# Window attention followed by a gated depthwise convolution: the turned maxima placed from ScalarE's queue, and another loop order in the diagonal matmuls

## The chip, the core and the metric

The kernel runs on one core of a Trainium2 chip. The metric is the device time of one execution in microseconds, the median of several runs. Five engines work side by side, each through its own list of instructions: TensorE (PE in the profile; its weight loads are PEld), VectorE (DVE), ScalarE (ACT), GpSimd (POOL) and SyncE (SP), which here only issues transfers. They wait for each other by semaphores. A transfer (DMA) is issued by an engine on that engine's queue and counts up a semaphore when it has landed.

## The reference

A 1x1 convolution with batch norm turns 48 channels into 96. These are three branches of 32 channels, each with self-attention in windows of 2x2, 4x4 and 8x8 pixels (8 heads of 2 channels, queries used as keys, values apart). A second 1x1 convolution brings the result back to 48 channels. Then a small gate is computed from the image's mean, and with it a depthwise 3x3 convolution, of which a mask keeps 4 taps, with weights of its own for each image and channel.

```python
# per branch: t = windows of the rolled projection; q, v of 2 channels per head
attn = softmax(einsum('nhic,nhjc->nhij', q, q))
out = einsum('nhij,nhjc->nhic', attn, v)
...
x = einsum('oc,bchw->bohw', w_out, concat(outs)) + b_out
t = relu(batchnorm(x.mean(axis=(2, 3)) @ w1.T))
wt = (t @ w2.T + b2).reshape(b * 48, 1, 3, 3) * MASK      # taps (0,0) (0,1) (0,2) (1,0)
out = depthwise_conv(x.reshape(1, b * 48, 48, 48), wt, padding=1) + bias
```

The batch is 8, the image 48 x 48, all in float32.

## The kernel before

The work is one hand-written program per engine. The input lies in 6 bands of 8 pixel rows; a band has 384 pixels for each of 8 images and is cut into 3 minis of 128 pixels. First `br1` (windows of 16 pixels, scores for 32 columns at a time, `NS` = 4 steps per mini) goes over its 6 bands, then `br2` (windows of 64 pixels, `NS` = 8 steps). The branch with 2x2 windows (names ending in 0) is computed beside them. So there are 36 minis, and a `slot` on each engine does the work of one mini and part of the next.

For one mini, PE first computes the scores (`first_pass`, L560, through the matmul at L547), DVE takes each row's maximum (L1065) and splits its negative into two bfloat16 parts (`hilo`). PE turns them (`turn_max`, L538), ScalarE copies the turned maxima into `mt` (`copy_max`, L807 to L813), and SP places `mt` as rows 126 and 127 of the tile `right` (`place_max`, L367 to L370). With these rows in place the second pass over the same scores (`second_pass`, L562, waits for `max_placed`) gives scores minus maximum; ScalarE takes the exponential (L833), and PE multiplies with the values (`weighted_v`, L583). The copy for the next mini stands in the middle of a mini's slot, in step 2 of 4 for `br1` and step 4 of 8 for `br2`; on ScalarE the remaining exponentials of the slot come behind it. `mt` is one tile, so the next `copy_max` waits until the previous transfer has landed.

SP's list is in program order: per band `write_parts` (six transfers at L365, after POOL's `split`), then three times `place_max` for the next mini and `load_ring` (nine transfers, L377 and L382, after the mini's last second pass).

The end of the program is one stage after another: the last normalization, the second 1x1 convolution (L705, L713), the gate (L719 to L1181) and the depthwise convolution. Of its 384 rows (image and channel), tile 0 of 128 rows is computed on DVE (L1188, L1192). Tiles 1 and 2 are computed on PE (L730 to L742), as matmuls with diagonal 32 x 32 weights `diag_w` on float32 data: row group `g` (32 partitions of input), column group `q` (32 partitions of output, a strip of 6 image rows, 288 columns) and tap `a`. One block `i` of four is 4 x 4 x 4 = 64 such products, all four taps added up in PSUM; the trace has 512 matmuls for the 256 products, two each. Block `i` writes the PSUM banks `4 * (i % 2) + g`. ScalarE moves each bank out with the bias (L871, waits for `conv_psum`), SP and at the very end ScalarE store the strips (L433, L877), and SP stores DVE's rows (L439).

Of the kernel before, what the change touches and what calls it, by code (L numbers as in the profile page):

```python
# [30 lines left out]
P = 128  # L31
# [5 lines left out]
MINIS = TOK // P  # L37
# [7 lines left out]
MAXROW = P - 2  # L45
# [7 lines left out]
CELL_ROWS = 6  # L53
# [3 lines left out]
TAPS = 4  # L57
TAP_AT = [(0, 0), (0, 1), (0, 2), (1, 0)]
# [65 lines left out]
def mini_after(f, after, k, wp):  # L124

    if wp + 1 < MINIS:
        return f, k, wp + 1
    return *band_after(f, after, k), 0
# [97 lines left out]
def attention_conv(nc, xw, w_in, bn, w_out, vec, w1t, bn1, w2t, b2t, cst, perm1_d, perm2_d, pat, out):  # L226
    br1 = Branch(1, 32, 1)
    br2 = Branch(2, 64, 0, before=br1)
    br1.perm_d, br2.perm_d = perm1_d, perm2_d
    with ExitStack() as ctx:  # L230
# [13 lines left out]
        for f in (br1, br2):  # L244
# [35 lines left out]
        right = [sb(f"right_{i}", [P, B * P * HEADS], BF16) for i in range(MINIS)]  # L280
# [3 lines left out]
        mt = sb("mt", [P, P], BF16)  # L284
# [29 lines left out]
        s = Signals(sem)  # L314
# [5 lines left out]
        diag_ready, conv_psum, conv_out, conv_step, tap_step, stored = (  # L320
            sem(n) for n in ("diag_ready", "conv_psum", "conv_out", "conv_step", "tap_step", "stored"))
# [15 lines left out]
        @block.sync  # L337
        def _(sp):
            sp.dma_start(xband[:, :, 0:br1.load_rows, :], xw[:, :, br1.first_row:br1.first_row + br1.load_rows, :])\
                .then_inc(s.x_loaded, 16)  # L340
            for dst, src in FIRST_CONSTS:
                sp.dma_start(dst, src).then_inc(first_in, 16)
            for dst, src in CONSTS:
                sp.dma_start(dst, src).then_inc(const_in, 16)

            def load_x0(k):
                sp.dma_start(xband0[:, :, :, :], xw[:, :, bass.ds(k * ROWS + 1, ROWS), :]).then_inc(s0.x_loaded, 16)


            def load_x(f, k):  # L350
                sp.dma_start(xband[:, :, 0:f.load_rows, :],
                             xw[:, :, bass.ds(k * ROWS + f.first_row, f.load_rows), :]).then_inc(s.x_loaded, 16)

            def write_parts(f, k):

                sp.wait_ge(s.split_done, f.band0 + k + 1)
                for dram, at, count, first, step in (
                        (f.left_d, 0, 3, 0, 0), (f.left_d, 3, 2, 1, 0), (f.left_d, 5, 1, 2, 0),
                        (f.right_d, 0, 3, 0, 1), (f.right_d, 3, 2, 0, 1), (f.right_d, 5, 1, 0, 1)):
                    if step:  # L360
                        src = parts[:, first:first + count, :]
                    else:
                        src = parts[:, first:first + 1, :].to_broadcast([P, count, TOK])
                    dst = dram[bass.ds(k, 1), :, at:at + count, :].rearrange("k p s t -> p (k s) t")
                    sp.dma_start(dst, src).then_inc(s.scr_written, 16)  # L365

            def place_max(f, k, wp):  # L367

                sp.wait_ge(s.mt_copied, f.mini0 + MINIS * k + wp + 1)
                sp.dma_start(right[wp][MAXROW:P, :].rearrange("o (x t) -> o x t", t=P), mt[:, :]).then_inc(s.max_placed, 16)  # L370

            def load_ring(f, k, wp):
                rows = QROWS
                t0 = wp * P
                parts_of = "k (b hc) s t -> (k hc s) b t"
                src = f.left_d[bass.ds(k, 1)].rearrange(parts_of, b=B)
                sp.dma_start(left[wp][0:rows, :, :], src[:, :, t0:t0 + P]).then_inc(ring_loaded[wp], 16)  # L377
                src = f.right_d[bass.ds(k, 1)].rearrange(parts_of, b=B)
                per = rows // HEADS
                for h in range(HEADS):  # L380
                    r = slice(h * per, (h + 1) * per)
                    sp.dma_start(right[wp][r, h * B * P:(h + 1) * B * P].rearrange("p (b t) -> p b t", b=B),  # L382
                                 src[r, :, t0:t0 + P]).then_inc(ring_loaded[wp], 16)


            load_x0(0)
            write_parts(br1, 0)
            sp.wait_ge(s.scr_written, 16 * SPLIT)
            sp.wait_ge(s.right_zeroed, MINIS)
            for wp in range(MINIS):  # L390
                load_ring(br1, 0, wp)
                if wp == 0:
                    sp.wait_ge(s.projv_done, 1)
                    load_x(br1, 1)
            place_max(br1, 0, 0)

            for f, after in ((br1, br2), (br2, None)):
                def body(k):
                    f1, k1 = band_after(f, after, k)
                    f2, k2 = band_after_next(f, after, k)  # L400
                    if f is br1 and not is_first(k):

                        sp.wait_ge(s0.proj_done, 2 * k)
                        load_x0(k)
                    if f1 is not None:
                        write_parts(f1, k1)
                    for wp in range(MINIS):
                        fm, km, wpm = mini_after(f, after, k, wp)
                        if fm is not None:
                            place_max(fm, km, wpm)  # L410
                        if f1 is None:
                            continue
                        if wp == 0:
                            sp.wait_ge(s.scr_written, 16 * SPLIT * (f1.band0 + k1 + 1))

                        sp.wait_ge(s.t_done, f.steps(MINIS * k + wp + 1))
                        load_ring(f1, k1, wp)
                        if wp == 1 and f2 is not None:

                            sp.wait_ge(s.projv_done, f1.band0 + k1 + 1)  # L420
                            load_x(f2, k2)

                over_bands(body)


            def store_quarter(i, q):

                t, d = QUADS[4 * i][0:2]
                sp.wait_ge(conv_step, 4 * i + 4)
                src = quads[t - 1][32 * q:32 * q + 32, d, :, :]  # L430
                at = (4 * d + q) * CELL
                dst = rows[t].rearrange("(g i) n -> i g n", i=32)[:, :, at:at + CELL]
                sp.dma_start(dst, src).then_inc(stored, 16)  # L433

            def store_rows(i):

                r0, r1 = ROW_STORES[i]
                sp.wait_ge(conv_out, i + 1)
                sp.dma_start(rows[0][:, r0 * WD:r1 * WD], res0[:, r0:r1, :].rearrange("p r c -> p (r c)")).then_inc(stored, 16)  # L439

            sp.wait_ge(s0.proj_done, 2 * BANDS)
            sp.dma_start(w2_sb, w2t).then_inc(w2_in, 16)

            for i in range(4):
                if i == 3:
                    store_rows(0)
                for q in range(4 if i < 3 else 2):
                    store_quarter(i, q)
            store_rows(1)

            sp.wait_ge(stored, 16 * (16 + len(ROW_STORES)))
# [3 lines left out]
        def _(pe):  # L455
# [238 lines left out]
            for g in range(4):  # L694
                at = TILES * TAPS * RED + 2 * g
                mm = pe.matmul(ps[:, MISC_B, at:at + 2], spread[:, g, :, :].rearrange("p q m -> p (q m)"), vec_sb[:, 1, 1:3],
                               start=True, stop=True, skip_group_check=True)
# [20 lines left out]
            for t in range(TILES):  # L718
                mm = pe.matmul(ps[0:96, MISC_A, 0:1], w1_sb[:, t, :], pooled[:, t:t + 1], start=(t == 0), stop=(t == TILES - 1))  # L719
# [10 lines left out]
            for i in range(4):  # L730
                t, d = QUADS[4 * i][0:2]
                if i >= 2:
                    pe.wait_ge(conv_step, 4 * (i - 1))
                for g in range(4):
                    for a, (dr, dc) in enumerate(TAP_AT):
                        for q in range(4):
                            r = (4 * d + q) * CELL_ROWS + dr
                            pr = slice(32 * g, 32 * g + 32)
                            mm = pe.matmul(ps[32 * q:32 * q + 32, 4 * (i % 2) + g, 0:CELL], diag_w[pr, t - 1, a, :],  # L739
                                           x1[t][pr, r:r + CELL_ROWS, dc:dc + WD], start=(a == 0), stop=(a == TAPS - 1),  # L740
                                           skip_group_check=True)
                    mm.then_inc(conv_psum, 1)  # L742


        @block.scalar
        def _(act):
# [60 lines left out]
            def copy_max(f, k, wp):  # L807

                m = f.mini0 + MINIS * k + wp
                act.wait_ge(s.mt_done, m + 1)  # L810

                need(act, s.max_placed, 16 * m)
                act.activation(mt[:, :], ps[:, MISC_B, 0:P // 2].bitcast(BF16), ACT.Copy).then_inc(s.mt_copied, 1)  # L813

            ready_q(br1, 0)
            ready_v(br1, 0)
# [56 lines left out]
            t, d = QUADS[-1][0:2]  # L873
# [415 lines left out]
```

## Time and profile before

| | |
|---|---|
| Time, median of 3 runs | 505.44 us (503.4 to 507.73) |
| The profiled execution's own time | 505.29 us |
| Its span, first to last instruction | 503.5 us |
| PE busy | 380.3 us |
| DVE busy | 302.8 us |
| ACT busy | 223.1 us |
| POOL busy | 129.1 us |
[...]

The span is what the profile explains; the time has 1.8 us more around it. A busy share is an average over the whole program, and what a change is worth is decided in the stage that it touches, so the rows below are taken from single stages: the depthwise convolution at the end, and the path of the maxima in the attention. "issue" in a row is idle time in which the engine waited for nothing that the profile shows.

### The profile page before, as it was taken

The numbers are of one execution on the slowest core, as the hardware profiler recorded it, in microseconds if no ns is written. First come the engines' busy times: TensorE is split into PE (matmuls) and PEld (weight loads), VectorE is DVE, ScalarE is ACT, GpSimd is POOL, SyncE is SP. The second block draws the span as 40 slices with busy tenths as digits, with TensorE's granted clock in tenths as the row PEclk, the third lists the DMA queues.
The fourth block names the chain that finished last, engine by engine and source line by source line (L and its number), as shares of the span: only waits on it lengthen the run. The fifth ranks groups of instructions, "written<-read, shape, count | busy, mean of one in ns | idle before, by whom it ended". The sixth has DMA issues, their size and how long they took to land.

```text
span 503.5 us, 19239 instructions
## 1 busy us (share of the span) xinstructions
PE 380.3 (76%) x8578; PEld 216.3 (43%) x8578; DVE 302.8 (60%) x449; ACT 223.1 (44%) x488; POOL 129.1 (26%) x111
## 2 busy tenths in 40 slices
PE   2046787686877788798876887878788787996995
PEld 0013545454554554443532443434343344543662
DVE  3963357768967779878577566865667661204400
ACT  2105644546546454343543565564645654142221
POOL 7942144352445414635402002020020000000000
PEclk9999988899989978867987899999999998898555
DMA  7373462455635536233143234334342101000225
GB/s 211 114 135 115 109 181 65 101 162 114 176 72 121 164 87 184 64 82 107 35 90 84 79 90 129 69 87 130 92 129 67 37 15 42 0 1 0 49 56 181
DMA packets 90350, 48.15 MB, mean 96 GB/s; under 512 B 66396, under 2 KB 88124, under 8 KB 90268
## 3 DMA queue, kind: packets, MB, share of 16 engines
q1 hardware_dynamic: 89980, 46.63, 36.1%
q8 instruction: 68, 1.11, 0.9%
q10 hardware_dynamic: 288, 0.30, 0.2%
q14 instruction: 14, 0.11, 0.1%
HBM read 28.02 MB, written 17.69 MB: 91 GB/s over the span
## 4 chain that ended last, share of the span: by engine, by line
PE 45%; DVE 22%; issue 9%; ACT 8%; SPq 6%; DMA 5%; POOL 4%; ACTq 0%; POOLq 0%
PE ps L547 10%; DVE mx L1065 9%; PE ps L583 9%; PE ps L739 7%; ACT prob L833 6%; PE ps L463 4%; PE ps L604 4%; SPq L365 3%; PE ps L705 3%; DVE rden L1088 3%; SPq L382 2%; PE ps L713 2%; PE ps L529 2%; DMA right<-mt 2%; PE ps L496 2%
## 5 line engine op out<-in xcount | busy, mean ns | idle before, releaser
L1065 DVE TENSOR_REDUCE mx<-ps 128x8 f32<-128x512 f32 (+1 forms) x216 | 140.3, 686 | 112.2 <-PE ps L547 111.3
L547 PE MATMUL ps<-right,left 126*32 126x256 bf16 (+3 forms) x1728 | 148.4, 343 | 57.9 <-ACT prob L833 17.5
L833 ACT ACTIVATE prob<-ps 128x512 f32<-128x512 f32 x216 | 125.1, 596 | 108.7 <-PE ps L547 105.3
L547 PEld LDWEIGHTS ps<-right,left 126*32 126x32 bf16 (+3 forms) x1728 | 56.5, 106 | 131.1 <-ACT prob L833 39.9
L583 PE MATMUL ps<-prob,vmz 128*24 128x32 f32 (+1 forms) x4608 | 72.8, 216 | 21.3 <-ACT prob L833 12.6
L583 PEld LDWEIGHTS ps<-prob,vmz 128*24 128x24 f32 x4608 | 62.5, 108 | 41.8 <-issue 20.0
L463 PE MATMUL ps<-xband,w_in_sb 96*32 96x192 f32 (+1 forms) x480 | 38.0, 431 | 11.2 <-DMA bn_sb<-in_bn 7.1
L934 POOL TENSOR_TENSOR parts<-yq,ones 128x384 bf16<-128x384 f32 x12 | 13.5, 1123 | 125.8 <-ACT yq L754 119.0
L911 POOL TENSOR_TENSOR e<-yq 128x1536 f32<-128x1536 f32 x6 | 19.7, 3290 | 71.9 <-ACT yq L754 71.9
L796 ACT ACTIVATE vmz<-ps 32x128 f32<-32x128 f32 (+1 forms) x108 | 32.5, 301 | 10.5 <-POOL vmz L896 9.6
L1088 DVE RECIPROCAL rden<-ps 128x384 f32<-128x384 f32 x12 | 30.6, 2548 | 10.9 <-PE ps L604 10.9
L739 PE MATMUL ps<-right,prob 32*32 32x288 f32 x512 | 35.1, 681 | 1.5 <-DVE prob L1181 1.5
L604 PE MATMUL ps<-oev,perm 128*32 128x96 f32 (+1 forms) x960 | 29.0, 270 | 3.9 <-issue 2.9
L917 POOL TENSOR_TENSOR pv<-e,yv 128x1536 f32<-128x1536 f32 x6 | 20.7, 3451 | 40.0 <-ACT e L769 40.0
L754 ACT ACTIVATE yv<-ps,shift,inv 128x384 f32<-128x384 f32 x18 | 12.1, 672 | 35.2 <-PE ps L463 35.2
L739 PEld LDWEIGHTS ps<-right,prob 32*32 32x32 f32 x512 | 20.6, 162 | 15.2 <-issue 14.3
L604 PEld LDWEIGHTS ps<-oev,perm 128*32 128x32 f32 x960 | 22.8, 112 | 9.4 <-issue 7.8
L754 ACT ACTIVATE yq<-ps,shift,inv 128x384 f32<-128x384 f32 x18 | 12.1, 672 | 32.2 <-PE ps L463 30.2
L496 PE MATMUL ps<-e,cst_sb 128*128 128x384 f32 x48 | 23.8, 582 | 1.5 <-DVE e L1036 1.3
L463 PEld LDWEIGHTS ps<-xband,w_in_sb 96*32 96x32 f32 x480 | 14.7, 125 | 21.8 <-issue 7.4
L529 PE MATMUL ps<-cst_sb,yv 128*128 128x128 f32 x72 | 19.8, 360 | 4.4 <-ACT yv L754 2.2
L871 ACT ACTIVATE omap<-ps,derived 128x288 f32<-128x288 f32 x16 | 8.0, 501 | 31.8 <-PE ps L739 31.8
(88 smaller groups left out, 344.4 us busy)
## 6 DMA issues: line engine op xcount, KB each, us to landing
xband<-in_xw SPq DMA_DIRECT2D x12, 624.0 KB, 5.2
left<-left_d SPq DMA_DIRECT2D x36, 192.0 KB
right<-right_d SPq DMA_DIRECT2D x288, 24.0 KB
xband<-in_xw SPq DMA_DIRECT2D x6, 702.0 KB, 5.7
left_d<-parts SPq DMA_DIRECT2D x12, 288.0 KB
right_d<-parts SPq DMA_DIRECT2D x12, 288.0 KB
left_d<-parts SPq DMA_DIRECT2D x12, 192.0 KB
right_d<-parts SPq DMA_DIRECT2D x12, 192.0 KB
```

The costliest lines, as they stand in the source:

```text
L463: mm = pe.matmul(ps[32 * g:32 * g + 32, dst_bank, at:at + count], weights, view(g), start=(at == 0), stop=True, skip_group_check=True)
L496: pe.matmul(ps[:, SCORE0_BANKS[i % 2], 0:TOK], pair, e0[:, i, :, :].rearrange("p j w -> p (j w)"), start=True, stop=True).then_inc(s0.scor ...
L529: pe.matmul(ps[:, MISC_B, 0:P], yv[:, wp * P:(wp + 1) * P], ident, start=True, stop=True)\
L547: mm = pe.matmul(ps[n * w:n * w + n, bank, t * HEADS * n:(t + 1) * HEADS * n], left[wp][0:rows, b, n * w:n * w + n], right_view(f, wp)[0:r ...
L583: mm = pe.matmul(ps[32 * bl:32 * bl + PVROWS, PV_BANK, quad * P + kq * n:quad * P + (kq + 1) * n], vmz[wp][:, at:at + PVROWS], prob[:, b / ...
L604: mm = pe.matmul(view[32 * g:32 * g + 32, :, w, :], f.perm[:, which, w, kpar, :], oev[:, :, quad, kq * n:(kq + 1) * n], start=(kpar == 0), ...
L739: mm = pe.matmul(ps[32 * q:32 * q + 32, 4 * (i % 2) + g, 0:CELL], diag_w[pr, t - 1, a, :], x1[t][pr, r:r + CELL_ROWS, dc:dc + WD], start=( ...
L754: return act.activation(dst, ps[:, bank, 0:TOK], ACT.Identity, bias=shift[:, j:j + 1], scale=inv[:, j:j + 1])
L796: last = act.activation(dst, src, ACT.Copy)
L833: act.activation(prob[:, step, :], ps[:, T_BANK + step % 2, :], ACT.Exp).then_inc(s.exp_done, 1)
L1065: dve.tensor_reduce(mx[:, step * BANK // n:(step + 1) * BANK // n], ps[:, S_BANK + step % 2, :].rearrange("p (x n) -> p x n", n=n), AX.X, ...
L1088: dve.reciprocal(rden[:, :], ps[:, DEN_BANK, 0:TOK]).then_inc(s.rden_done, 1)
```

## The change

Two edits that have nothing to do with each other.

The transfer of `mt` into `right` goes from SP's list to ScalarE's, directly behind the copy that fills `mt`; ScalarE first waits for its own copy. SP's `place_max` and its calls go. In the diagonal matmuls the loop over the row groups `g` goes from outermost to innermost, so that four matmuls in a row use four row groups, and the signals for the four banks of a block all come with the last tap of the last strip.

```diff
-            def place_max(f, k, wp):
-                sp.wait_ge(s.mt_copied, f.mini0 + MINIS * k + wp + 1)
-                sp.dma_start(right[wp][MAXROW:P, :].rearrange("o (x t) -> o x t", t=P), mt[:, :]).then_inc(s.max_placed, 16)
...
-            place_max(br1, 0, 0)
...
                     for wp in range(MINIS):
-                        fm, km, wpm = mini_after(f, after, k, wp)
-                        if fm is not None:
-                            place_max(fm, km, wpm)
...
-                for g in range(4):
-                    for a, (dr, dc) in enumerate(TAP_AT):
-                        for q in range(4):
-                            r = (4 * d + q) * CELL_ROWS + dr
+                for a, (dr, dc) in enumerate(TAP_AT):
+                    for q in range(4):
+                        r = (4 * d + q) * CELL_ROWS + dr
+                        for g in range(4):
                             pr = slice(32 * g, 32 * g + 32)
                             mm = pe.matmul(ps[32 * q:32 * q + 32, 4 * (i % 2) + g, 0:CELL], diag_w[pr, t - 1, a, :],
                                            x1[t][pr, r:r + CELL_ROWS, dc:dc + WD], start=(a == 0), stop=(a == TAPS - 1),
                                            skip_group_check=True)
-                    mm.then_inc(conv_psum, 1)
+                            if (a, q) == (TAPS - 1, 3):
+                                mm.then_inc(conv_psum, 1)
...
                 act.activation(mt[:, :], ps[:, MISC_B, 0:P // 2].bitcast(BF16), ACT.Copy).then_inc(s.mt_copied, 1)
+                act.wait_ge(s.mt_copied, m + 1)
+                act.dma_start(right[wp][MAXROW:P, :].rearrange("o (x t) -> o x t", t=P), mt[:, :]).then_inc(s.max_placed, 16)
```

ScalarE's list in the second mini of the program (slot `br1`, band 0, mini 1), before; `prob` is the exponential, `vmz` the spread values, `mt` the copy of the maxima:

```order
L833 ACTIVATE prob<-ps 128x512 [waits t_done]
L796 ACTIVATE vmz<-ps 32x32x2x2 [waits vmz_zeroed,vt_done]
L796 ACTIVATE vmz<-ps 32x32x2x2 x3
L833 ACTIVATE prob<-ps 128x512 [waits t_done]
L813 ACTIVATE mt<-ps 128x128 [waits max_placed,mt_done]
L833 ACTIVATE prob<-ps 128x512 [waits t_done]
L754 ACTIVATE yv<-ps,shift,inv 128x384 [waits vt_done,projv_done]
```

and the same place after the change (line numbers are lower by 5 to 9, since SP's part got shorter):

```order
L827 ACTIVATE prob<-ps 128x512 [waits t_done]
L788 ACTIVATE vmz<-ps 32x32x2x2 [waits vmz_zeroed,vt_done]
L788 ACTIVATE vmz<-ps 32x32x2x2 x3
L827 ACTIVATE prob<-ps 128x512 [waits t_done]
L805 ACTIVATE mt<-ps 128x128 [waits max_placed,mt_done]
L807 DMA right<-mt 2x64x128 [waits mt_copied]
L827 ACTIVATE prob<-ps 128x512 [waits t_done]
L746 ACTIVATE yv<-ps,shift,inv 128x384 [waits vt_done,projv_done]
```

One transfer has come in between the copy and the slot's last exponential; this happens 36 times.

SP's list at the first two bands of `br1`, before, from the writing of a band's split parts (`left_d`, `right_d`) on:

```order
L365 DMA right_d<-parts 128x768
L365 DMA right_d<-parts 128x384
L370 DMA right<-mt 2x64x128
L377 DMA left<-left_d 96x8x128
L382 DMA right<-right_d 12x8x128 x8
L370 DMA right<-mt 2x64x128
L377 DMA left<-left_d 96x8x128
L382 DMA right<-right_d 12x8x128 x8
```

and after:

```order
L365 DMA right_d<-parts 128x768
L365 DMA right_d<-parts 128x384
L372 DMA left<-left_d 96x8x128
L377 DMA right<-right_d 12x8x128 x8
L372 DMA left<-left_d 96x8x128
L377 DMA right<-right_d 12x8x128 x8
```

SP no longer stops for the maxima. The 256 diagonal products read alike in such a list before and after (same form, same number); their new order is that of the loops in the diff.

## Rows read from the trace of the kernel before

**Rows 1.** The page's first part: busy time, share of the span, instructions.
```profile
span 503.5 us, 19239 instructions
PE 380.3 (76%) x8578; PEld 216.3 (43%) x8578; DVE 302.8 (60%) x449; ACT 223.1 (44%) x488; POOL 129.1 (26%) x111
```

**Rows 2.** Chain that ended last, in time: start us, us, what.
```profile
187.80 3.95 DMA right<-mt
...
344.20 3.17 DMA right<-mt
...
375.46 3.16 DMA right<-mt
...
462.22 35.14 PE ps L739 x512
```

**Rows 3.** L739 alone: window, its length, busy us (instructions in it), clock, DMA.
```profile
core 0: us, PE busy (x) PEld busy (x), PEclk, DMA share, GB/s
462.20:462.65 0.45, 0.43 (x4) 0.21 (x8) 0.50 0.00 0
...
463.61:464.09 0.48, 0.48 (x8) 0.22 (x4) 0.50 0.00 0
464.09:464.57 0.48, 0.48 (x12) 0.25 (x12) 0.50 0.00 0
464.57:465.05 0.48, 0.48 (x16) 0.25 (x8) 0.50 0.00 0
...
474.36:482.67 8.31, 8.31 (x136) 5.21 (x128) 0.50 0.31 73
```

**Rows 4.** L739's own instructions: duration in ns (min/median/max), starts.
```profile
L739 PE MATMUL ps<-right,prob x512: 653/682/684, 462.2 to 496.7; 32*32 32x288 f32 x171
```

**Rows 5.** Same columns as rows 3, all engines: the stages at the end.
```profile
431.42:434.83 3.41, 3.29 (x4) 1.51 (x5) 0.07 (x1) 0.27 (x1) 0.00 (x0) 0.50 0.00 0
434.83:462.14 27.31, 23.49 (x99) 11.81 (x97) 2.46 (x11) 10.49 (x30) 0.00 (x0) 1.00 0.00 1
462.14:503.50 41.36, 35.12 (x512) 20.57 (x512) 9.31 (x5) 8.02 (x16) 0.00 (x0) 0.50 0.31 87
```

**Rows 6.** Instructions brought to PE (page, queues) and PE's timeline around three stops.
```profile
q8 instruction: 68, 1.11, 0.9%
...
136.85 0.41 PE L583 MATMUL ps<-prob,vmz 128*24 128x32 f32 x26 [0.16 <-issue]
...
140.78 0.77 PE L604 MATMUL ps<-oev,perm 128*32 128x96 f32 x26 [1.26 <-issue]
...
145.39 0.26 PE L583 MATMUL ps<-prob,vmz 128*24 128x32 f32 x7 [0.88 <-issue]
```

**Rows 7.** Timeline of the end: ScalarE's last move, the last stores.
```profile
497.38 0.50 ACT L871 ACTIVATE omap<-ps,derived 128x288 f32<-128x288 f32 x1 [1.48 <-PE ps L739]
497.91 0.87 ACTq L877 DMA_DIRECT2D out<-omap  x2
...
498.74 0.62 SPq L439 DMA_DIRECT2D out<-omap  x1
```

**Rows 8.** Same columns as rows 5: two stretches with stores, the last column GB/s.
```profile
492.00:493.00 1.00, 1.00 (x25) 0.64 (x12) 0.00 (x0) 0.00 (x0) 0.00 (x0) 0.50 1.04 279
493.00:494.50 1.50, 1.50 (x32) 0.84 (x28) 0.00 (x0) 0.50 (x1) 0.00 (x0) 0.50 1.02 372
```

**Rows 9.** The tile mt: its copy and its transfer (ns), and who waited for it.
```profile
L813 ACT ACTIVATE mt<-ps x36: 271/277/279, 33.2 to 412.7; 128x128 bf16<-128x128 bf16 x36
L370 SPq DMA_DIRECT2D right<-mt x36: 510/532/647, 35.6 to 413.0; - x36
...
  PE ps L547: 7.9, 6
```

**Rows 10.** Waits from 34 to 50 us, then PE's timeline: start, us, what, [idle before].
```profile
PE ps L547 <- DMA right<-mt: 4.1, 2, 3.1
...
54.34 0.62 PE L547 MATMUL ps<-right,left 126*32 126x256 bf16 x16 [1.54 <-DMA right<-right_d]
```

**Rows 11.** Timeline, two slots of br1: a slot's last exponential, PE's weighted values.
```profile
43.71 0.60 ACT L833 ACTIVATE prob<-ps 128x512 f32<-128x512 f32 x1
44.36 0.71 PE L583 MATMUL ps<-prob,vmz 128*24 128x32 f32 x62 [0.26 <-ACT prob L833]
...
209.47 0.60 ACT L833 ACTIVATE prob<-ps 128x512 f32<-128x512 f32 x1
210.19 1.07 PE L583 MATMUL ps<-prob,vmz 128*24 128x32 f32 x64
```

**Rows 12.** Timeline of ScalarE in a slot of br2: the copy and what follows.
```profile
382.90 0.27 ACT L813 ACTIVATE mt<-ps 128x128 bf16<-128x128 bf16 x1
384.09 1.08 ACT L833 ACTIVATE prob<-ps 128x512 f32<-128x512 f32 x2 [0.92 <-PE ps L547]
```

## Prediction, made before the changed kernel ran

> **What bounds the kernel now.** I read the page first: PE is the busiest engine, 380.3 of 503.5 us [rows 1]. Then the chain that ended last, in order of time, to see where the two edits lie on it. The diagonal matmuls are its longest piece, 35.14 us at one stretch, with nothing beside them that could take their place; the transfer of the maxima appears three times, with 3.95, 3.17 and 3.16 us [rows 2]. So the loop order acts on a stretch that sets the end microsecond for microsecond, and the queue acts on some 10 us at most.
>
> The windows over L739 show how the 512 matmuls run. In the first 0.48 us only four run at once, one per column group; the counts of 8 that follow are four that end and four that start. From 464.09 on, 12 and then 16 are counted per 0.48 us, so four to eight start: a second row group has begun while the first still has matmuls to come. In the steady part one block of 128 matmuls takes 8.31 us [rows 3]. One matmul occupies its 32 x 32 tile for 0.48 us, and 512 x 0.48 / 35.12 gives 7.0 running on average, where the array has 16 tiles. The reader is to see two things: two row groups run together without lengthening the 0.48 us, and there is no third one, since the list offers all 32 matmuls of a row group before those of the next.
>
> **The change, part by part.**
>
> *Loop order.* Nothing is added or removed, 512 matmuls as before. With `g` innermost the list offers four row groups within every strip, so all 16 tiles find work. Then a block is 8 rounds of 0.48 us and the stage 32 rounds, 15.4 us. [...]
>
> A second limit lies close. PE's instructions come in portions: 17,156 matmuls and weight loads over 68 packets are 252 each, and PE's unexplained stops at 136.85, 140.78 and 145.39 end 3.93 and 4.61 us apart, a portion apiece [rows 6]. The stage has 1024 instructions, four portions: 15.7 to 18.4 us if all four must be brought, 11.8 us for three if one is held already because PE waited just before. The stage before the change needed one portion per 8.31 us and so never saw this. I take 16.0 us, the matmuls' 15.8 with 0.2 for supply; 11.8 and 18.4 are the bounds. Term: 16.0 - 35.1 = **-19.1 us**.
>
> [...]
>
> *Signals at the block's end.* ScalarE now finds four banks at once, 4 x 0.50 = 2.0 us per block. For blocks 0 to 2 the next block's matmuls (3.9 us, other banks) hide that; if a block took under 2.0 us, they would not. Behind the last matmul one move of 0.50 becomes four [rows 7]: **+1.5 us**, at least 1.0 if they overlap a little.
>
> *Stores.* From the end of the last move (497.88) to the span's end is 5.6 us, for four strips and half of DVE's rows [rows 7]. That stays, if the earlier stores are through. They now come every 3.9 instead of 8.3 us. Four strips (590 KB) take 2.1 us at 279 GB/s, half of the rows (590 KB) 1.6 us at 372 GB/s [rows 8]; after block 2, both must pass, 3.7 us, before block 3's strips, which come 3.9 us later. So 0, with +1 as the upper bound.
>
> *Queue of the maxima.* SP loses 36 issues of 0.53 us [rows 9]; ScalarE gains them behind the copy, with a wait for its own copy. What the trace doesn't have is this issue on ScalarE; the nearest rows are SP's 0.53 and ScalarE's two stores, 0.87 together [rows 7]. I take 0.6 with the wait. What is queued behind it is the slot's remaining exponentials, and PE's weighted values wait for them. In `br2` ScalarE idles 0.92 us there [rows 12], so 0.6 is hidden. In `br1` it is not: in nine of the 18 slots, from that at 43.71 to that at 209.47, the last exponential ends within 0.15 us of L583's start (44.31 against 44.36, 210.07 against 210.19) [rows 11]. Upper bound: 9 x 0.6 = +5.4 us.
>
> The gain: PE waited 7.9 us in six places for the maxima [rows 9]. Of that, 4.1 us lie at the start [rows 10], where PE then stands 1.54 us for the ring (the transfer `right<-right_d`) at 54.34; coming there sooner only lengthens that wait. So 3.8 us at most are to be had, where SP came late or the transfer queued behind others of SP. Later slots of `br1` likewise end in waits that would swallow a delay. Between -3.8 and +5.4 I take **0**: several of the nine delayed places run into those same waits, so that loss and gain shrink together.
>
> **Sum.** -19.1 + 1.5 + 0 + 0 = -17.6 us. The profiled execution's own time is 505.29 us (span 503.5 and 1.8 around it), 0.15 under the median; so 505.29 - 17.6 = **487.7 us**.
>
> **The rivals.**
>
> *The clock rises.* [...] Chance 0.20.
> [...]
>
> *Fewer tiles overlap.* Today's overlap is 7.0 of a possible 8 in two row groups; four groups may do worse, from a limit that two never met. At ten running, 512 x 0.48 / 10 = 24.6 us: -10.5 + 1.5, 496.3 us. For it speaks that no row shows three groups at once; against it, that the second cost nothing. Chance 0.13.
> [...]
>
> *ScalarE's issue is on the path.* All nine delays count and nothing is gained: 487.7 + 5.4 = 493.1 us. For it: the exponentials' margins; against it: the waits behind them. Chance 0.10.
>
> *The order does nothing.* If PE's own queue already picks tiles freely, only the moves change: 505.29 + 1.5 = 506.8 us. Against it: 7.0 of 16. Chance 0.04.
>
> *Slower.* If matmuls that share a column group can't overlap when they stand next to each other, four run at a time, as at the stage's start: 61.4 us, +26.3 + 1.5, 533 us. It decides from where fewer than 7.0 run on average. Against it: the second row group shares its column groups with the first today. Chance 0.03.
>
> **How the numbers follow.** The forecast as summed has 0.50, the clock's rise 0.20, fewer tiles 0.13, ScalarE 0.10, no effect 0.04, slower 0.03. The predicted time is the forecast's, 487.7 us. The range reaches down past the clock's case with a little of the maxima's gain, and up to ScalarE's case: 483.5 to 493.5; left out are fewer tiles, no effect and slower, 0.20 together. A measurement of this kernel can tell about 1% (5 us) from no change. Faster by more than that: 0.50 + 0.20 + 0.13 + 0.10 = 0.93; within 1%: 0.04; slower: 0.03.
>
> **What would show it.** In the changed profile the diagonal matmuls' windows should count 32 per 0.48 us (16 ending, 16 starting) and their piece of the chain should be about 16 us; stops named "issue" of a microsecond or more inside it would show the supply. The granted clock there tells the first rival. Four moves of 0.50 us should follow the last matmul, and 5.6 us of stores. For the maxima: L583's wait for the exponential should grow in `br1`, PE's wait for `right<-mt` should fall from 7.9 us, and the time at which the last stage begins should stay within 2 us of 462.2. The forecast is wrong if that start moves by 4 us or more, or if the stage takes over 20 us.

## The result, and the profile after

| | before | after |
|---|---|---|
| Time, median | 504.47 us (4 runs, 503.4 to 507.73) | 485.07 us (4 runs, 484.21 to 486.42) |
| Ratio | | 0.9607, 95% interval 0.9555 to 0.966 |
| The profiled execution's own time, span | 505.29, 503.5 us | 484.21, 482.0 us |
| Stage of the diagonal matmuls | 35.14 us [rows 2] | 15.9 us |
| Mean granted TensorE clock | 0.891 | 0.934 |

The change brought 19.4 us, within the range and 2.6 us below the 487.7 us forecast. The chain of work that ended last, from the weights to the end (start us, us, what):

```profile
458.30 0.43 DVE prob L1175
...
458.87 9.59 PE ps L730 x312
468.46 0.93 issue
469.38 3.06 PE ps L730 x109
472.44 1.51 issue
473.95 0.81 PE ps L730 x19
474.76 1.66 ACT omap L865 x4
```

L730 is the matmul's line now. One piece of 35.14 us has become three with two stops between, from 458.87 to the first move at 474.76: 15.9 us. Behind it four moves take 1.66 us. The windows over L730 alone show what is in these pieces (window, its length, PE busy (instructions in it), weight loads, clock, DMA share, GB/s):

```profile
460.00:462.00 2.00, 2.00 (x82) 1.40 (x66) 0.50 0.00 0
462.00:464.00 2.00, 2.00 (x97) 1.81 (x72) 0.80 0.03 8
464.00:466.00 2.00, 2.00 (x119) 2.00 (x102) 1.00 0.00 1
466.00:468.00 2.00, 2.00 (x114) 1.92 (x95) 1.00 0.95 221
468.00:470.00 2.00, 1.07 (x55) 0.51 (x35) 1.00 0.87 200
470.00:472.00 2.00, 2.00 (x109) 1.66 (x94) 1.00 0.69 185
472.00:474.00 2.00, 0.49 (x27) 0.05 (x11) 1.00 0.57 127
```

At 460 to 462 us 66 of the 82 start in the window and 16 were running before it: 33 per us, which is 16 at a time with 0.48 us each. That is the forecast's picture. Then it ends: the granted clock goes from 0.50 to 1.00 between 462 and 464 us, a matmul's own duration falls from 682 ns, as before [rows 4], to 401 (medians up to 462 and from 464 us on), and PE stops twice for nothing that the profile shows. Before, the clock stayed at 0.50 through all of the stage [rows 5]. From 464 to 468 us the weight loads (PEld) are busy 3.92 of 4.00 us, at some 50 starts per us (102 and 95 in 2 us). Four 64 x 64 tiles, in a run below, make 18 starts per us at 1.00, which is 0.22 us each; at that pace 16 tiles could take 72 (an estimate). Whether the loads hold PE back there, no run separates.

For the maxima, the transfer out of the tile `mt` (durations in ns, then who waited) and PE's waits (us in total, times, longest):

```profile
L807 ACTq DMA_DIRECT2D right<-mt x36: 517/532/1147, 34.7 to 409.1; - x36
...
  PE ps L538: 6.9, 8
```

```profile
PE ps L574 <- ACT prob L827: 18.4, 41, 0.9
PE ps L538 <- ACT prob L827: 17.9, 34, 0.6
```

PE's wait for the transfer is 6.9 us, and was 7.9 [rows 9]. That is no gain yet: in the profiles below it is 5.4 to 7.9 us where SyncE issues the transfer, and 6.2 to 8.8 where ScalarE issues it once. The weighted values (L574, before L583) wait 18.4 us for the exponentials; before it was 12.6 us in 33 places, and the profiles below agree (12.6 to 13.2 us without an issue on ScalarE, 15.5 to 18.9 with one). So ScalarE's issue does delay PE, as forecast, and whether that costs time is for the experiments. The last stage begins at 458.87 and not at 462.22 us [rows 2]: 3.35 us that no term of the sum has. The profiled execution before is one of the slower ones of its kernel (505.29 us at a clock of 0.891, where the later sets have medians of 501 to 503 us), as are those with two issues and with the issue set aside below.

### The profile page after: what moved, and what is told of

The parts are those of the page before. It is cut to its first block, busy times and chain, and to the rows that moved or that the text cites. A ratio compares the mean times of both kernels' runs of the same rounds, so it can differ in the third digit from the quotient of the medians.

```text
span 482.0 us, 19239 instructions
## 1 busy us (share of the span) xinstructions
PE 353.9 (73%) x8578; PEld 202.9 (42%) x8578; DVE 303.7 (63%) x449; ACT 222.6 (46%) x488; POOL 128.0 (27%) x111
## 4 chain that ended last, share of the span: by engine, by line
PE 41%; DVE 24%; ACT 11%; issue 9%; DMA 6%; SPq 5%; POOL 3%; ACTq 0%; POOLq 0%
PE ps L538 10%; DVE mx L1059 10%; PE ps L574 9%; ACT prob L827 8%; PE ps L595 5%; PE ps L454 4%; PE ps L696 3%; PE ps L730 3%; SPq L377 3%; DMA right<-mt 3%; DVE rden L1040 3%; PE ps L704 2%; PE ps L520 2%; DMA right_d<-parts 2%; DVE hilo L1073 2%
## 5 line engine op out<-in xcount | busy, mean ns | idle before, releaser
L538 PE MATMUL ps<-right,left 126*32 126x256 bf16 (+3 forms) x1728 | 146.2, 337 | 55.6 <-ACT prob L827 17.9
L574 PE MATMUL ps<-prob,vmz 128*24 128x32 f32 (+1 forms) x4608 | 70.7, 214 | 20.8 <-ACT prob L827 18.4
L574 PEld LDWEIGHTS ps<-prob,vmz 128*24 128x24 f32 x4608 | 60.9, 107 | 41.2 <-ACT prob L827 23.5
L928 POOL TENSOR_TENSOR parts<-yq,ones 128x384 bf16<-128x384 f32 x12 | 9.9, 828 | 123.4 <-ACT yq L746 116.3
L595 PE MATMUL ps<-oev,perm 128*32 128x96 f32 (+1 forms) x960 | 27.7, 264 | 5.5 <-issue 4.8
L487 PE MATMUL ps<-e,cst_sb 128*128 128x384 f32 x48 | 22.0, 542 | 4.3 <-DVE e L1030 3.8
L520 PE MATMUL ps<-cst_sb,yv 128*128 128x128 f32 x72 | 19.4, 355 | 3.6 <-DVE ident_b L998 2.2
L805 ACT ACTIVATE mt<-ps 128x128 bf16<-128x128 bf16 x36 | 9.9, 275 | 24.8 <-PE ps L529 24.5
L520 PEld LDWEIGHTS ps<-cst_sb,yv 128*128 128x128 f32 x72 | 11.9, 208 | 16.3 <-issue 11.3
```

The costliest lines, as they stand in the source:

```text
L487: pe.matmul(ps[:, SCORE0_BANKS[i % 2], 0:TOK], pair, e0[:, i, :, :].rearrange("p j w -> p (j w)"), start=True, stop=True).then_inc(s0.scor ...
L520: pe.matmul(ps[:, MISC_B, 0:P], yv[:, wp * P:(wp + 1) * P], ident, start=True, stop=True)\
L538: mm = pe.matmul(ps[n * w:n * w + n, bank, t * HEADS * n:(t + 1) * HEADS * n], left[wp][0:rows, b, n * w:n * w + n], right_view(f, wp)[0:r ...
L574: mm = pe.matmul(ps[32 * bl:32 * bl + PVROWS, PV_BANK, quad * P + kq * n:quad * P + (kq + 1) * n], vmz[wp][:, at:at + PVROWS], prob[:, b / ...
L595: mm = pe.matmul(view[32 * g:32 * g + 32, :, w, :], f.perm[:, which, w, kpar, :], oev[:, :, quad, kq * n:(kq + 1) * n], start=(kpar == 0), ...
```

## The experiments

The kernel before ran beside each set of them; its medians were 501.0, 503.0, 501.7 and 502.1 us in the four sets, so ratios are compared.

**The loop order alone.** The kernel before with only the new loops.

> The loop order alone; SyncE still issues the transfer of the maxima. Theory A (the loop order brings all, the queue nothing): the last stage starts at about 462 us as before, takes 15.8 us, and the time is 505.0 - 19.3 + 1.2 = 486.9 us, ratio 0.965. Theory B (the 3.35 us by which the last stage began sooner in the changed kernel came from the queue): the stage starts at 462 us here too, and the time is 3.4 us above that of both changes, 488.4 against 485.1. Theory C (the 3.35 us are a difference between executions): the start lies near 459 us here too, and the time equals that of both changes, 485.1. [...]

Measured: ratio 0.9628, interval 0.9573 to 0.9683 (483.82 us). Its profile has the same stage, from 457.6 us, with stops of 1.51 and 0.96 us, and the clock's rise from 0.50 to 1.00; without any change of the queue the start is 4.6 us earlier than before. So the earlier start isn't the queue's. Theory C holds, and the loop order brings all of the gain that can be measured.

**The changed kernel again**, on the same chip and beside the same runs.

> The changed kernel once more, beside the others on the same chip: 484 to 486.5 us by every theory; its last stage starts at 458 to 460 us if the start's 3.35 us belong to the kernel, and anywhere from 458 to 462 us if they belong to the execution.

Measured: 0.9666, interval 0.9613 to 0.9719 (485.48 us). Its last stage starts at 461.0 us, in the first profile at 458.9. Three further kernels below are equal to it up to this stage, and start it at 455.2, 458.4 and 460.5 us. The place of the start is a matter of the execution, over 5.8 us.

**The queue alone.**

> The queue alone; row groups outermost as before. Theory A (the queue is worth nothing): 504 to 506 us, ratio 1.000, last stage from 462 us. Theory B (it brings what the start moved): last stage from 459 us, 501.5 us, ratio 0.993. Rival of the prediction (ScalarE's issue on the path): up to 5.4 us slower, 510 us, ratio 1.011. In all of them the stage of the diagonal matmuls takes 35.1 us at granted clock 0.50.

Measured: 1.0046, interval 1.0014 to 1.0079: slower by 2.3 us, with 0.7 to 4.0 us as bounds. The diagonal stage takes 35.15 us at 0.50. Theory A is nearest, but the queue is not free; the rival's 5.4 us lie above the bounds.

**ScalarE's issue doubled.**

```diff
...
-                act.dma_start(right[wp][MAXROW:P, :].rearrange("o (x t) -> o x t", t=P), mt[:, :]).then_inc(s.max_placed, 16)
+                for o in range(2):
+                    act.dma_start(right[wp][MAXROW + o:MAXROW + o + 1, :].rearrange("o (x t) -> o x t", t=P),
+                                  mt[64 * o:64 * o + 64, :]).then_inc(s.max_placed, 16)
```

> Both changes, and the transfer of the maxima cut into two halves, so that ScalarE issues twice per slot: 36 further issues of 0.5 us. Theory A (loss and gain of the queue run into the same waits and shrink): within 1.5 us of the changed kernel, 485 to 486.5 us. Rival (what ScalarE does behind the copy is on the path in nine slots of the first branch): 9 x 0.5 = 4.5 us more, 489.6 us.

Measured: 0.9932, interval 0.9898 to 0.9965 (496.81 us). Against 0.9666 that is 2.7%, 13 us: far beyond both expectations. A slot of `br2`, first with one issue (the changed kernel), then with two; timeline of ScalarE, start, us, line, operation, [idle before]:

```profile
379.03 0.27 ACT L805 ACTIVATE mt<-ps 128x128 bf16<-128x128 bf16 x1
379.33 0.56 ACTq L807 DMA_DIRECT2D right<-mt  x1
380.22 1.70 ACT L827 ACTIVATE prob<-ps 128x512 f32<-128x512 f32 x3 [0.92 <-PE ps L538]
```

```profile
304.96 0.27 ACT L805 ACTIVATE mt<-ps 128x128 bf16<-128x128 bf16 x1
305.26 2.20 ACTq L808 DMA_DIRECT2D right<-mt  x2
307.51 1.70 ACT L829 ACTIVATE prob<-ps 128x512 f32<-128x512 f32 x3 [2.27 <-issue]
```

With one issue, the exponential behind it waits for PE: 0.56 us are covered by the 0.92, as before the change [rows 12]. With two, the second issue alone lasts 0.61 to 1.83 us, and the exponential starts right behind it. The slot shown is one of the long ones: most gaps behind the copy are 1.2 to 1.3 us, and seven of the 18 are 1.5 to 2.4. In the 18 slots of `br2` the sum of these gaps is 9 us more than with one.

**Two issues in the first branch only.**

```diff
...
+                if f is br1:
+                    for o in range(2):
...
+                else:
+                    act.dma_start(right[wp][MAXROW:P, :].rearrange("o (x t) -> o x t", t=P), mt[:, :]).then_inc(s.max_placed, 16)
```

> Both changes, and the transfer of the maxima cut into two halves as before, but in the first branch alone; in the second ScalarE issues it once. With two issues in both branches the time was 2.7% above that of the changed kernel against the same runs (ratios 0.9932 and 0.9666). Theory (the first branch's delays run into waits that are there anyway, and the loss lies in the second branch, where two issues outlast the 0.92 us that ScalarE idles): ratio 0.963 to 0.970, 484 to 487 us. Rival (the loss lies in the first branch, whose exponentials end just ahead of the weighted values): ratio 0.985 to 0.994, 495 to 499 us.

Measured: 0.9757, interval 0.9706 to 0.9808 (490.47 us). Neither holds alone. Against 0.9666 the first branch costs 0.9%, 4.6 us (0.9 to 8.3 by the intervals), and the remaining 1.75%, 8.8 us (5.7 to 11.8), belong to the second: about the 9 us by which its exponentials come late. In `br1` the gap behind the copy goes from 0.61 to 1.2 us or more in 17 slots, 13.8 us together, and about a third of it arrives at the end.

**ScalarE's issue without the earlier transfer.** The loop order alone; SyncE still places the maxima, and ScalarE issues a copy of `mt` to a tile that nobody reads.

```diff
...
+                act.wait_ge(s.mt_copied, m + 1)
+                act.dma_start(spare[:, :], mt[:, :]).then_inc(s.copied_aside, 16)
```

> The loop order alone (SyncE issues the transfer of the maxima), and ScalarE issues a transfer of the same 32 KB and wait, to a tile that nobody reads, at the place where the changed kernel issues the real one. So ScalarE has the cost of the issue without what an earlier start may bring. Theory (loss of several us, partly paid back by the earlier transfer): 3 to 5.4 us over the loop order alone, 487 to 489 us. Rival (there is neither loss nor gain worth the name): within 1.5 us of the loop order alone, 484 to 485.5 us.

Measured: 0.9615, interval 0.9551 to 0.9678 (484.15 us), beside 0.9628 for the loop order alone. The 3 to 5.4 us are not to be seen: the difference is -0.7 us, with -4.9 to 3.6 by the intervals. In `br1`, where with the loop order alone the next exponential starts about when the copy ends, it now starts 0.55 us behind it:

```profile
42.45 0.27 ACT L817 ACTIVATE mt<-ps 128x128 bf16<-128x128 bf16 x1
42.76 0.47 ACTq L819 DMA_DIRECT2D spare<-mt  x1
43.28 0.60 ACT L839 ACTIVATE prob<-ps 128x512 f32<-128x512 f32 x1 [0.55 <-PE ps L549]
```

In `br1` the exponentials come 8.8 us later in all, 0.55 us in nearly every slot, and at most 3.6 us of that reach the end: the greater part is lost in waits that are there anyway. Whether the 2.3 us that the queue alone costs come from what is left of this delay, these intervals can't tell; that stays open.

**Column groups innermost.**

```diff
-                    for q in range(4):
-                        r = (4 * d + q) * CELL_ROWS + dr
-                        for g in range(4):
-                            pr = slice(32 * g, 32 * g + 32)
+                    for g in range(4):
+                        pr = slice(32 * g, 32 * g + 32)
+                        for q in range(4):
+                            r = (4 * d + q) * CELL_ROWS + dr
```

> Both changes, but the column groups innermost instead of the row groups: taps, then row groups, then column groups. Sixteen tiles stand within sixteen matmuls of the list here too. Theory (the list has to offer all tiles within a few matmuls, whichever group is innermost): the stage takes 15 to 16.5 us, the time is that of the changed kernel, 485 us. Rival (four matmuls of different row groups have to stand next to each other): between 24 and 35 us for the stage, 494 to 505 us.

Measured: 0.9635, interval 0.9568 to 0.9702 (484.14 us); the stage runs from 455.18 to 471.05 us, 15.9 us, with stops of 1.54 and 0.99. So the theory holds: with the taps outside both groups, it does not matter which of the two is innermost.

**Two row groups at a time.**

```diff
+                for g0 in (0, 2):
                     for a, (dr, dc) in enumerate(TAP_AT):
                         for q in range(4):
...
-                        for g in range(4):
+                            for g in (g0, g0 + 1):
```

> Both changes, but two row groups at a time: all taps and strips of row groups 0 and 1, then of 2 and 3. The list offers eight tiles. [...] Rival (it was the interleaving of any two row groups that mattered, not the number of tiles): the same 15.8 us as with four.

Measured: 0.9663, interval 0.9586 to 0.974 (487.12 us). The windows over the matmuls (L731 here), columns as above:

```profile
460.00:462.00 2.00, 2.00 (x60) 1.34 (x49) 0.50 0.00 0
...
466.00:468.00 2.00, 2.00 (x54) 1.78 (x49) 0.50 0.27 56
468.00:470.00 2.00, 2.00 (x67) 1.42 (x49) 0.63 0.97 236
470.00:472.00 2.00, 2.00 (x98) 1.84 (x80) 1.00 0.05 11
472.00:474.00 2.00, 2.00 (x99) 1.78 (x82) 1.00 0.68 138
```

The stage takes 19.35 us without a stop, and the rival's 15.8 us fall: the number of tiles on offer matters. The clock rises from 0.50 to 1.00 here too, 11 us into the stage instead of 4. In 460 to 462 us 49 weight loads stand for 49 starts, 24 per us, which is 12 at a time: more than the eight that one pair offers, so the next pair begins early. The stage is 3.5 us longer than with four row groups; the time differs by less than can be told, and two of the four last moves are over earlier.

**Half the columns.** Every matmul moves 144 columns, half of each strip is left out; the moves read the half twice.

```diff
-                            mm = pe.matmul(ps[32 * q:32 * q + 32, 4 * (i % 2) + g, 0:CELL], diag_w[pr, t - 1, a, :],
-                                           x1[t][pr, r:r + CELL_ROWS, dc:dc + WD], start=(a == 0), stop=(a == TAPS - 1),
+                            mm = pe.matmul(ps[32 * q:32 * q + 32, 4 * (i % 2) + g, 0:CELL // 2], diag_w[pr, t - 1, a, :],
+                                           x1[t][pr, r:r + CELL_ROWS // 2, dc:dc + WD], start=(a == 0), stop=(a == TAPS - 1),
```

> Both changes, and every diagonal matmul moves 144 columns instead of 288: half of each strip is left out (the moves to SBUF read the half twice, so that their length stays). Instructions as before. Theory (supply of instructions sets the stage's length): 12 to 14.5 us, with longer stops named issue, 4 to 4.6 us from the end of one to the end of the next. Rival (the matmuls' time sets it): half of 15.8, 8 us. Rival (the weight loads set it, 512 at 20 ns): 10 to 11 us without stops of over 0.5 us. The time falls by as much as the stage.

PE's timeline over the stage, first of the changed kernel, then with half the columns (start, us, line, operation, count, [idle before]):

```profile
458.87 9.59 PE L730 MATMUL ps<-right,prob 32*32 32x288 f32 x365 [1.49 <-DVE prob L1175]
469.38 3.06 PE L730 MATMUL ps<-right,prob 32*32 32x288 f32 x128 [0.93 <-issue]
473.95 0.73 PE L730 MATMUL ps<-right,prob 32*32 32x288 f32 x19 [1.51 <-issue]
```

```profile
460.52 4.71 PE L730 MATMUL ps<-right,prob 32*32 32x144 f32 x237 [1.49 <-DVE prob L1176]
465.96 2.10 PE L730 MATMUL ps<-right,prob 32*32 32x144 f32 x128 [0.74 <-issue]
470.25 2.87 PE L730 MATMUL ps<-right,prob 32*32 32x144 f32 x128 [2.20 <-issue]
474.27 0.75 PE L730 MATMUL ps<-right,prob 32*32 32x144 f32 x19 [1.15 <-issue]
```

Half the matmuls' work, and the stage goes from 15.9 to 14.6 us only, the upper edge of the theory's 12 to 14.5. The stops end at 465.96, 470.25 and 474.27: 4.29 and 4.02 us apart. They stand at the same places of the list in both kernels, behind 365 and 493 matmuls, with half the columns behind 237 too, and between two of them lie 128 matmuls, with their weight loads 256 instructions: a portion. PE's instruction queue (q8) shows the rest. In the changed kernel one packet lands at 467.9 us and one at 472.6, and the two stops end 1.5 and 1.4 us later; with half the columns packets land at 464.5, 468.8 and 472.9 us, and the three stops end 1.4 to 1.5 us later. The first of these comes while no store moves data (DMA share 0.00 from 464 to 466 us), so stores in the way are not needed for a stop. The supply theory holds, and both rivals fall: in the changed kernel the bringing of PE's instructions sets the length of the later part of the stage. The time of the one execution, 484.28 us, says nothing on its own, as its stage began at 460.52.

**64 x 64 tiles**, to need fewer instructions: a diagonal of 64 channels, half a block's strips stored at a time.

```diff
...
+                for h in range(2):
+                    for a, (dr, dc) in enumerate(TAP_AT):
+                        for q in range(2):
+                            r = (4 * d + 2 * h + q) * CELL_ROWS + dr
+                            for g in range(2):
+                                pr = slice(64 * g, 64 * g + 64)
+                                mm = pe.matmul(ps[64 * q:64 * q + 64, 4 * (i % 2) + 2 * h + g, 0:CELL], diag_w[pr, t - 1, a, :],
```

> The loop order alone, with 64 x 64 tiles in place of 32 x 32: a diagonal of 64 channels, 128 matmuls and 128 weight loads instead of 512 each, four tiles running; half a block's strips are stored as soon as they are moved. [...] With the clock's rise 483.8 - 4 to 6 = 478 to 480 us, ratio 0.954. [...]

Measured: 0.9753, interval 0.9705 to 0.98 (489.11 us). The expectation was mis-sized by two: each product is two matmuls, as in the kernel before, so there are 256, or 64 rounds of four. The windows over them (L740):

```profile
456.00:458.00 2.00, 1.92 (x16) 1.15 (x20) 0.50 0.00 0
458.00:460.00 2.00, 2.00 (x28) 1.25 (x24) 0.72 0.00 0
460.00:462.00 2.00, 2.00 (x40) 1.30 (x36) 1.00 0.00 0
...
470.00:472.00 2.00, 2.00 (x40) 1.33 (x36) 1.00 0.70 159
```

The clock rises from 0.50 to 1.00 3 us into the stage and PE never stops; 17.28 us are the matmuls themselves. At 1.00, 36 start and 40 are counted in 2 us, so four run at a time: the stops are gone and so is half the parallel work, four tiles of 64 channels for sixteen of 32. No run shows the 4 to 6 us that the expectation took off for the clock's rise; the stage is 1.4 us longer than the 15.9 of the changed kernel. The time is longer than with the loop order alone by 1.25%, some 6 us, and so by more than these 1.4 us; the profiled execution, of 481.92 us, does not show that difference, and why it is there these runs don't say.

**The rows stored earlier.** Two kernels: the loop order alone with both halves of DVE's rows issued ahead of the last block's strips, and the 64 x 64 tiles with the halves ahead of the last two blocks.

```diff
...
                 if i == 3:
                     store_rows(0)
+                    store_rows(1)
```

> The loop order alone, and SyncE issues DVE's second half of rows ahead of the last block's strips instead of behind them. Theory (the 5.6 us at the end are the 1.18 MB that are issued together there, and DVE's half could have gone while the DMA engines had room): the tail behind the last move becomes 5.6 - 1.6 = 4.0 us, the time 1.6 us under the loop order alone, 482.2 us, ratio 0.960. Rival (the DMA engines are busy through the stage, so that what goes earlier pushes the strips back): the tail stays at 5.6 us and the time with it.

> The 64 x 64 tiles and DVE's rows stored in two turns ahead of the last two blocks' strips. Theory: the sum of both, 476 to 479 us, ratio 0.951; from then on the 3.5 MB of stores (11.7 us at the rates of the kernel before) and their issues on SyncE set the end. Rival (the stores bind already with the 64 x 64 tiles): equal to the 64 x 64 tiles alone.

Measured: 0.9623, interval 0.9569 to 0.9677 (483.66 us), and 0.9629, interval 0.9565 to 0.9693 (485.23 us). In the first, the last move ends at 476.16 and the span at 481.8 us: 5.6 us as ever, with the DMA engines full from 476 on (all engines; PE, clock, DMA share, GB/s):

```profile
474.00:476.00 2.00, 0.43 (x19) 1.00 0.99 246
476.00:478.00 2.00, 0.00 (x0) 0.78 1.01 408
478.00:480.00 2.00, 0.00 (x0) 0.50 1.01 334
```

In the first kernel the rival holds: what goes earlier pushes the strips back. In the second neither expectation does: 0.9629 is faster than the 64 x 64 tiles alone (0.9753) by some 6 us, and slower than the theory's 0.951. From the last move to the span's end it takes 4.5 us there and 5.9 with the tiles alone, which is part of the difference; the rest is open. No version was found that beats the loop order alone by more than the intervals.

## Why the prediction was right, and where it wasn't

**Loop order, -19.1 us.** Measured in the two profiles: 35.14 to 15.9 us, -19.2. The size was right, the step's working was wrong. The 15.8 us that the sum takes for the matmuls are the author's estimate, and no run shows them: the matmuls ran at granted 0.50, 33 starts per us, for the first 4 us only. Then the clock rose to 1.00, as the first rival had it, and the supply, 0.2 us on top in the forecast, set the rest: two stops of 0.93 and 1.51 us in the chain, each ended by a portion's arrival, and 14.6 us left of the stage with half the columns. The forecast's too slow clock and its too cheap supply cancelled, so that the size came out by luck. The supply's bounds, 11.8 to 18.4 us, did hold the answer, and portions 3.93 and 4.61 us apart [rows 6] were the right price: 4.29 and 4.02 with half the columns. What failed was to let only one of the two, clock or supply, be other than in the kernel before.

The granted clock rose from 0.50 to 1.00 some 4 us into the stage with 16 tiles running, 11 us in with two row groups at a time, and in 35.1 us at 7.0 tiles not at all [rows 5]; what makes it rise, these runs don't show. Until then all 16 tiles were at work at 0.50, with 33 starts per us of 0.48 us each. The stops at the portions' ends took 2.4 us of 15.9.

**Signals at the block's end, +1.5 us.** 1.66 us for four moves instead of 0.50 [rows 7]: +1.2, since they follow each other every 0.4 us. Inside the stage they stay hidden: the chain there, 15.9 us, has no move in it.

**Stores, 0.** From the last move to the span's end 482.0 - 476.4 = 5.6 us, as before. The DMA engines' share is 0.84 and 1.06 in the two windows from 476 to 480 us, and the run that issues the rows earlier has the same 5.6 us with the engines as full: the tail is transfer time.

**Queue, 0 between -3.8 and +5.4.** The price of the issue was right: 0.61 us from copy to next exponential in `br1`, and 0.92 in `br2`, unchanged. That the waits of `br1` swallow most of it is shown by the issue set aside, where at most 3.6 of 8.8 us arrive, and by two issues, where 4.6 of 13.8 do. That `br2` has a cover of 0.92 us is borne out by the doubled issue, which loses 8.8 us there. The net, +2.3 us for the queue alone (0.7 to 4.0), is above the forecast's 0 and inside its bounds. The step that failed here is the gain: the forecast had loss and gain shrink together, and no gain can be read at all, since PE's wait for the transfer is no shorter with ScalarE's queue (6.2 to 8.8 us) than with SyncE's (5.4 to 7.9).

**Start of the last stage, within 2 us of 462.2.** It moved by 3.35 us. This was a poor sign: it tells executions apart, not kernels (455.2 to 461.0 us with equal programs up to there). It is also why the two profiles differ by 21.5 us in span and the terms make 18.0: -19.2 + 1.2. So the forecast's total of -17.6 us is good to 0.4 us for the terms that it has; as a ratio it is 0.965, beside the measured 0.9607 and 0.9666.

**The rivals.** "Fewer tiles" and "slower" fell with 16 running; "the order does nothing" fell with the loop order alone; "ScalarE's issue is on the path", with 5.4 us, is too much for one issue (at most 4.0 us) and is so at two.

## What to carry to other kernels

When a change more than doubles the speed of a stage at one limit, price the next limits together, since a faster stage can change the clock and use up its instructions at once, as here (granted 0.50 to 1.00, stops of 0.93 and 1.51 us); halving the work at equal instructions shows in one run which of them binds. What an issue of half a microsecond cost on a busy engine depended here on the idle time behind it, and on the waits of those that it delayed: 0.56 us beside 0.92 left the next exponential where it was, two issues cost almost their excess (8.8 of 9 us), and in `br1`, without such idle time, about a third of the delay arrived (4.6 of 13.8 us). Take as the sign of a step a duration inside its stage, not the time of day at which the stage begins.

## What was not expected of the hardware

A second issue of half the transfer directly behind the first took 0.61 to 1.83 us on ScalarE, against 0.47 us for most of the first ones (two issues in both branches). The granted clock also differed between stages of equal instructions: with half the columns it fell from 1.00 back to 0.50 behind the stop of 2.20 us, and with two row groups at a time it stayed at 0.50 for 11 us of unbroken matmuls.
